# Tables that place the work on the x1 tiles, a share of it for GpSimd, and loads by halves

## The diff under test

Tables STATS, MAKE and TURN now say in which quarter each x tile has its statistics, its normalisation and its turning. VectorE makes tiles 0 to 3, 6 and 7, ScalarE makes 4 and 5, and GpSimd makes 8 to 15. The weight folds before quarter 0 are two and not three, and the later ones have other quarters; their PSUM copies are divided otherwise between ScalarE and VectorE. The first two x tiles are loaded in two halves, and VectorE no longer waits for the constants ahead of the first statistics; ScalarE runs one Ln ahead of the first root. Residual tiles 2 to 15 are loaded on GpSimd's queue. Tiles of `h2` are loaded in two halves, the first as soon as 32 of the 64 matmuls on the earlier tile are done. The declarations of new semaphores are left out here.

```diff
--- before.py
+++ after.py
@@ -32,7 +32,16 @@
 LAST = {p: max(s for s, (q, _) in enumerate(STEPS) if q == p) for p in range(8)}
-TURN = [-1, -1, -1, -1, 3, 5, 6, 7, 8, 10, 12, 14, 16, 18, 20, 22]
+
+STATS = {4: 3, 5: 5, 6: 6, 7: 7, 8: 8, 9: 8, 10: 12, 11: 12, 12: 16, 13: 16, 14: 20, 15: 20}
+MAKE = {4: 4, 5: 6, 6: 7, 7: 7, 8: 9, 9: 10, 10: 13, 11: 14, 12: 17, 13: 18, 14: 21, 15: 22}
+TURN = {4: 5, 5: 7, 6: 7, 7: 7, 8: 10, 9: 11, 10: 14, 11: 15, 12: 18, 13: 19, 14: 22, 15: 23}
+BY_DVE = (0, 1, 2, 3, 6, 7)
+BY_GPSIMD = range(8, NT)
+
+
+def tiles_at(table, z):
+    return [t for t in sorted(table) if table[t] == z]
 def aux_jobs():
@@ -40,16 +49,22 @@
     mid = {z: [] for z in range(-1, 4 * NS)}
     end = {z: [] for z in range(-1, 4 * NS)}
-    for t, c in ((0, 0), (1, 1), (2, 2), (3, None)):
-        end[-1] += [("t", t, 0), ("t", t, 1)]
-        if c is not None:
-            end[-1] += [("w", c, j) for j in range(4)]
-    for z, c in ((0, 3), (1, 4), (2, 5), (3, 6), (4, 7), (28, 8), (29, 9), (30, 10), (31, 11)):
+    for kind, c in (("t", 0), ("t", 1), ("t", 2), ("w", 0), ("t", 3), ("w", 1)):
+        end[-1] += [(kind, c, j) for j in range(2 if kind == "t" else 4)]
+    for z, c in ((0, 2), (1, 3), (28, 8), (29, 9), (30, 10), (31, 11)):
         mid[z] += [("w", c, 0), ("w", c, 1)]
         end[z] += [("w", c, 2), ("w", c, 3)]
+    end[2] += [("w", 4, 0), ("w", 4, 1)]
+    mid[3] += [("w", 4, 2), ("w", 4, 3)]
+    mid[3] += [("w", 5, 0), ("w", 5, 1)]
+    end[3] += [("w", 5, 2), ("w", 5, 3)]
+    end[4] += [("w", 6, 0), ("w", 6, 1)]
+    mid[5] += [("w", 6, 2), ("w", 6, 3)]
+    end[5] += [("w", 7, j) for j in range(4)]
     for t in range(4, NT):
-        mid[TURN[t]].append(("t", t, 0))
-        end[TURN[t]].append(("t", t, 1))
+        late = t in (6, 7)
+        (end if late else mid)[TURN[t]].append(("t", t, 0))
+        (mid if t == 5 else end)[TURN[t]].append(("t", t, 1))
     for p in range(2, 7):
         for j in range(4):
             s = 8 + 4 * (p - 2) + j
@@ -67,7 +82,11 @@
 def on_act(job):
     kind, c, j = job
-    return kind == "t" or (kind == "w" and c < 2) or (kind == "w" and j % 2 == 0) or (kind == "o" and j % 2 == 1)
+    if kind == "t":
+        return (c, j) not in ((3, 1), (7, 1))
+    if kind == "w":
+        return j < 3 if c == 0 else j < 2 if c < 12 else j % 2 == 0
+    return j % 2 == 1
 def evac_count(a, act):
@@ -468,6 +489,7 @@
                     if tt == 0:
                         a = FILL_NO[("t", 4 * g + 3, 1)]
                         pe.wait_ge(s_auxA, evac_count(a, True))
+                        pe.wait_ge(s_auxD, evac_count(a, False))
                         folded(4 * p + 1)
                     if tt == 2:
                         folded(4 * p + 3)
@@ -576,33 +598,41 @@
                         pe.wait_ge(s_fc, v - 5)
                     else:
                         pe.wait_ge(s_f3, v - 53)
-                pe.wait_ge(s_hl[HB[v]], DMA * HN[v])
                 for m in range(NM):
+                    if m % 32 == 0:
+                        pe.wait_ge(s_hl[HB[v]][m // 32], DMA * HN[v])
                     if v == 0 and m == 60:
                         pe.wait_ge(s_hb, DMA)
                     h = pe.matmul(bank(fbank(v)), h2t[HB[v]][:, m, :], wp[q % 2][:, m, :],
                                   start=(m == 0), stop=(m == NM - 1))
+                    if m == 31:
+                        h.then_inc(s_pm, 1)
                 h.then_inc(s_pf, 1)
                 if rms_due(v) is not None:
                     rms_sum(rms_due(v))
         def vector_program(ve):
             def stats_x(t):
-                ve.wait_ge(s_x[t % NX], DMA * (t // NX + 1))
+                if t < 2:
+                    ve.wait_ge(s_xh[t], DMA)
+                else:
+                    ve.wait_ge(s_x[t % NX], DMA * (t // NX + 1))
                 for i in range(4):
+                    if t < 2 and i == 2:
+                        ve.wait_ge(s_x[t], DMA)
                     ve.bn_stats(st_x[:, 6 * i:6 * i + 6], xin[t % NX][:, i * T:(i + 1) * T]).then_inc(s_bn, 1)
                 ve.wait_ge(s_bn, 4 * (t + 1))
-                if 2 <= t < 6:
+                if t >= 2:
                     ve.wait_ge(s_srs, t - 1)
-                    ve.wait_ge(s_x1, t - 1)
-                elif t >= 6:
-                    ve.wait_ge(s_snm, t - 5)
+                    if t - 2 in BY_DVE or t - 2 in BY_GPSIMD:
+                        ve.wait_ge(s_x1, t - 1)
+                    else:
+                        ve.wait_ge(s_snm, sum(u not in BY_DVE for u in range(t - 1)))
                 ve.bn_aggr(mv_x[t % 2], st_x).then_inc(s_mv, 1)
                 ve.wait_ge(s_mv, t + 1)
                 ve.tensor_scalar(nm_x[t % 2], mv_x[t % 2][:, 0:1], -1.0, None, op0=ALU.mult).then_inc(s_st, 1)
-            def x1_first(t):
-
+            def x1_dve(t):
                 ve.wait_ge(s_srs, t + 1)
                 if t >= 2:
                     ve.wait_ge(s_aux, FILL_NO[("t", t - 2, 1)] + 1)
@@ -618,11 +648,14 @@
                 ve.wait_ge(s_aux, a + 1)
                 if kind == "w":
                     p, i = divmod(c, 4)
-                    if j == 1 and p >= 2:
+                    if p >= 2:
                         ve.wait_ge(s_mm, 4 * (LAST[p - 2] + 1))
                     dst = wf[p % 2][:, 4 * j:4 * j + 4, :].rearrange("p k (m r h e) -> p k m r h e", m=2, r=2, h=2)
                     src = bank(b).rearrange("p (k r e) -> p k r e", k=4, r=2)
                     ve.tensor_copy(dst[:, :, i // 2, :, i % 2, :], src).then_inc(s_auxD, 1)
+                elif kind == "t":
+                    g, tl = divmod(c, 4)
+                    ve.tensor_copy(x1T[:, g, 8 * j:8 * j + 8, tl * P:(tl + 1) * P], turn_view(b, j)).then_inc(s_auxD, 1)
                 else:
                     o = 4 * c + j
                     if o >= 4:
@@ -676,20 +709,20 @@
                 h.then_inc(s_val, 1)
             ve.memset(carry[:, :], 0.0).then_inc(s_car, 1)
-            ve.wait_ge(s_const, 2 * DMA)
             for t in range(4):
                 stats_x(t)
-                if t:
-                    x1_first(t - 1)
-            x1_first(3)
+                x1_dve(t)
+            ve.wait_ge(s_const, 2 * DMA)
             for job in JOBS[-1]:
                 aux_evac(job)
             for s in range(NS):
                 for tt in range(4):
                     z = 4 * s + tt
-                    for t in range(4, NT):
-                        if TURN[t] - 2 == z:
-                            stats_x(t)
+                    for t in tiles_at(STATS, z):
+                        stats_x(t)
+                    for t in tiles_at(MAKE, z):
+                        if t in BY_DVE:
+                            x1_dve(t)
                     for job in MID[z]:
                         aux_evac(job)
                     if tt == 1:
@@ -778,7 +811,10 @@
                     ve.wait_ge(s_yl, t)
                 ve.bn_aggr(mv_y, st_y[t % 2]).then_inc(s_ym, 1)
                 ve.wait_ge(s_yr, t + 1)
-                ve.wait_ge(s_xr[t % 2], DMA * (t // 2 + 1))
+                if t < 2:
+                    ve.wait_ge(s_xr[t], DMA)
+                else:
+                    ve.wait_ge(s_xg[t % 2], DMA * (t // 2))
                 if t == 0:
                     ve.wait_ge(s_nq, NS)
                     ve.wait_ge(s_rq, NS)
@@ -919,7 +955,7 @@
                 x1_root(t)
                 se.wait_ge(s_srs, t + 1)
                 se.activation(nr_x, nm_x[t % 2], AF.Copy, scale=rs_x[t % 2]).then_inc(s_snm, 1)
-                se.wait_ge(s_snm, t - 3)
+                se.wait_ge(s_snm, sum(u not in BY_DVE for u in range(t + 1)))
                 if t >= 2:
                     se.wait_ge(s_aux, FILL_NO[("t", t - 2, 1)] + 1)
                 se.activation(x1b[t % 2], xin[t % NX], AF.Identity, bias=nr_x, scale=rs_x[t % 2]).then_inc(s_x1, 1)
@@ -936,7 +972,7 @@
                     se.copy(x1T[:, g, 8 * j:8 * j + 8, tl * P:(tl + 1) * P], turn_view(b, j)).then_inc(s_auxA, 1)
                 elif kind == "w":
                     p, i = divmod(c, 4)
-                    if j == 0 and p >= 2:
+                    if p >= 2:
                         se.wait_ge(s_mm, 4 * (LAST[p - 2] + 1))
                     dst = wf[p % 2][:, 4 * j:4 * j + 4, :].rearrange("p k (m r h e) -> p k m r h e", m=2, r=2, h=2)
                     src = bank(b).rearrange("p (k r e) -> p k r e", k=4, r=2)
@@ -967,17 +1003,23 @@
                 se.activation(rq, lnf, AF.Exp, scale=-0.5).then_inc(s_rq, 1)
             se.wait_ge(s_const, 2 * DMA)
+            se.activation(ln_x, eps_ln, AF.Ln).then_inc(s_warm, 1)
+            se.wait_ge(s_warm, 1)
             x1_root(0)
             x1_root(1)
             for job in JOBS[-1]:
                 aux_evac(job)
-                if job in (("t", 0, 1), ("t", 1, 1)):
-                    x1_root(job[1] + 2)
+                if job == ("t", 0, 1):
+                    x1_root(2)
+                elif job == ("t", 2, 1):
```

(86 more changed lines are left out.)

## What the kernel has to compute

```python
def _layernorm(x, eps=1e-5):
    m = mean(x); v = var(x)                      # over the last axis
    return (x - m) / sqrt(v + eps)

def attn(x, W_q, W_kv, W_o):                     # 16 heads of 128
    q  = (x @ W_q.T).reshape(B, S, 16, 128)
    kv = (x @ W_kv.T).reshape(B, S, 16, 128)
    qf, kvf = fft(q), fft(kv)                    # each divided by its L2 norm over the head
    kvf = cumsum(kvf, axis=1)                    # along the sequence
    return ifft(qf * kvf).real.reshape(B, S, D) @ W_o.T

def ffn(x, W_fc, W_proj):                        # ternary weights, groups of 64
    h = square(relu(x @ ternary(W_fc).T))
    return rms_norm(h) @ ternary(W_proj).T

# x: (8, 2048, 2048) f32; W_q, W_kv, W_o: 2048 x 2048; W_fc: 8192 x 2048; W_proj: 2048 x 8192
x = x + _layernorm(attn(_layernorm(x), W_q, W_kv, W_o))
x = x + _layernorm(ffn(_layernorm(x), W_fc, W_proj))
```

## Baseline

| | us |
|---|---|
| median of three runs | 2629.45 |
| profiled execution, its own time | 2635.16 |
| profiled execution, span of the slowest core | 2633.6 |
| span of the fastest core in it | 2615.9 |
| TensorE matmul busy | 2533.1 (96%) |
| VectorE busy | 1917.8 (73%) |
| ScalarE busy | 1171.1 (44%) |
| GpSimd busy | 116.1 (4%) |

### One profiled run, no edit

How to read it: one execution, slowest core, us unless ns; L and a number is a source line. 1 busy time by engine, 2 the same in 40 slices (tenths; PEclk the granted TensorE clock), 3 DMA queues, 4 the chain that set the end, 5 groups by cost and what they waited for, 6 DMA issues and landing times.

```text
span 2633.6 us, 36471 instructions; the slowest of 8 cores (2615.9 to 2633.6 us)
## 1 busy us (share of the span) xinstructions
PE 2533.1 (96%) x12139; PEld 1190.3 (45%) x12384; DVE 1917.8 (73%) x2212; ACT 1171.1 (44%) x1301; POOL 116.1 (4%) x212
## 2 busy tenths in 40 slices
PE   5789999999999999999999999999999999999998
PEld 3344444444444444444444444444444444444443
DVE  5666666665675777777777777778899888875555
ACT  4654444433345544444455444434445444432221
POOL 1000000000000000000000000000000000000000
PEclk9989999999999999999999999999999999999999
DMA  9405555145674444444444444567656766676999
GB/s 217 138 2 98 104 98 97 23 160 184 204 210 131 89 80 84 93 81 80 94 77 91 84 81 88 114 188 213 190 146 186 215 185 176 196 212 198 340 326 329
DMA packets 162278, 388.46 MB, mean 148 GB/s; under 512 B 35120, under 2 KB 109232, under 8 KB 144048
## 3 DMA queue, kind: packets, MB, share of 16 engines
q1 hardware_dynamic: 130096, 264.47, 30.6%
q0 software_dynamic: 32000, 121.65, 26.0%
HBM read 377.69 MB, written 94.37 MB: 179 GB/s over the span
## 4 chain that ended last, share of the span: by engine, by line
PE 66%; DMA 14%; DVE 9%; issue 4%; ACT 4%; SPq 3%; DVEq 0%; POOL 0%; ACTq 0%; another core or an unknown queue 0%; POOLq 0%
PE pall L553 33%; PE pall L477 15%; PE pall L583 14%; DMA regM<-h_scr 4%; DVE regM L859 3%; DMA regM<-x_scr 2%; SPq L1208 2%; DMA regA<-x_scr 2%; DVE gs L711 2%; DMA out<-regA 1%; PE pall L532 1%; DMA regM<-x_in 1%; DMA regB<-x_in 1%; ACT regM L1047 1%; PE pall L440 1%
## 5 line engine op out<-in xcount | busy, mean ns | idle before, releaser
L553 PE MATMUL pall<-regB,regM 128*128 128x512 bf16 x4011 | 890.7, 380 | 4.5
L553 PEld LDWEIGHTS pall<-regB,regM 128*128 128x128 bf16 x4096 | 401.2, 98 | 470.4 <-issue 2.3
L477 PE MATMUL pall<-regA,regM 128*128 128x512 bf16 x1993 | 477.5, 384 | 11.1 <-ACT regA L936 8.7
L711 DVE TENSOR_REDUCE gs<-regM 128x128 f32<-128x2048 bf16 (+1 forms) x128 | 466.4, 3644 | 0.1
L583 PE MATMUL pall<-regA,regM 128*128 128x512 bf16 x2008 | 442.3, 379 | 8.6 <-DMA regM<-h_scr 6.4
L1065 ACT ACTIVATE regM<-pall 128x512 bf16<-128x512 f32 x256 | 152.6, 597 | 434.6 <-PE pall L553 431.5
L583 PE MATMUL pall<-regB,regM 128*128 128x512 bf16 x1506 | 332.1, 379 | 5.7 <-DMA regM<-h_scr 4.2
L583 PEld LDWEIGHTS pall<-regA,regM 128*128 128x128 bf16 x2048 | 199.9, 98 | 247.9 <-issue 9.7
L477 PEld LDWEIGHTS pall<-regA,regM 128*128 128x128 bf16 x2048 | 197.2, 99 | 226.6 <-issue 17.2
L1011 ACT ACTIVATE regM<-regM 128x2048 bf16<-128x2048 bf16 x128 | 244.2, 1908 | 69.0 <-DVE regB L751 27.6
L823 DVE TENSOR_TENSOR regM<-regM 128x512 bf16<-128x512 bf16 x256 | 107.9, 422 | 197.2 <-ACT regM L1065 196.8
(11 more groups left out here) (103 smaller groups left out, 1807.9 us busy)
## 6 DMA issues: line engine op xcount, KB each, us to landing
regM<-h_scr SPq DMA_DIRECT2D x49, 2048.0 KB, 9.6
regM<-wfc POOLq DMA_DIRECT2D x64, 512.0 KB, 5.9
regM<-wproj POOLq DMA_DIRECT2D x64, 512.0 KB, 6.4
h_scr<-regM SPq DMA_DIRECT2D x31, 1024.0 KB, 5.1
regB<-x_in SPq DMA_DIRECT2D x16, 1024.0 KB, 14.0
regM<-x_in SPq DMA_DIRECT2D x16, 1024.0 KB, 9.7
x_scr<-regM SPq DMA_DIRECT2D x16, 1024.0 KB, 8.0
regA<-h_scr SPq DMA_DIRECT2D x8, 2048.0 KB, 23.2
```

The source lines that it names most:

```text
L477: h = pe.matmul(bank(tt), wf[p % 2][:, k, tt * P:(tt + 1) * P], x1T[:, g, k, :], start=(k == 0), stop=(k == 15))
L553: h = pe.matmul(bank((n + 4) % 6), tern[m % 3][:, k, :], x3T[:, k, g * T:(g + 1) * T], start=(k == 0), stop=(k == 15))
L711: ve.tensor_reduce(gs[i % 2][:, 0:w], traw[i % 3].rearrange("p (j n) -> p n j", n=w), axis=AX.X, op=ALU.add, apply_absolute_value=True).th ...
```

## On the chip

The kernel needs nearly the same time, 0.46% more.

The changed kernel took 2646.64 us (median of six runs) beside 2636.27 us for the kernel before. The ratio is 1.0046, with a 95% interval of 1.0031 to 1.0061. The ratios in this document leave out executions in which part of the chip ran with a lower clock, so the medians agree with them only roughly. The profiled execution took 2645.79 us, with a span of 2643.6 us on its slowest core.

The account below looks back on a forecast made before the run. The prediction took TensorE to bound the kernel nearly everywhere, so gains come from its waits and lowered clock. Its terms, 3 + 12 + 3 + 3 + 4 + 5 = 30 us, led from 2629 to about 2600 us, range 2582 to 2617.

Parts of the forecast that it names:

- GpSimd is idle there and gets them a quarter or more ahead of their turning: I credit 12.: After the start: TensorE's four waits for tiles that ScalarE makes, 14.0 us in all, lose 12 us.
- a slow GpSimd: Steps where GpSimd makes tile pairs: at ten times VectorE's 1.35 us, time near 2650 us; slower by over 0.5%: chance 0.04.
- That places in the new tables remove the waits: Same 12 us credit: tiles made a quarter or more ahead of turning end most of TensorE's 14.0 us of waits.
- A first tile some 6 us earlier, credited with 3 us: Kernel start: TensorE's 18.7 us wait for the first normalised tile shortens; 3 us credited because the DMA engines are busy.
- 3 us for the turned tiles ahead of a step: Ahead of a step: waits of 8.7 us for turned tiles lose perhaps 3; tiles 6 and 7 still turn before quarter 8.
- The clock giving back 3 us: Stretch with granted clock 0.90 over 41.09 us of work: costs about 4 us, some 3 return with gaps closed.
- 4 us for the residual loads on GpSimd's queue: Output projection: residual loads leave SyncE's queue, where stores and turned loads stood ahead, saving 4 of 5.8 us.
- 5 us for `h2` by halves: Last product: h2 loads start half a tile earlier, saving 5 of 10.6 us, as DMA traffic fills the last slices.

## Afterwards

### Why the prediction was wrong

The forecast was 2600 us (2582 to 2617) from 2629 us, a gain of about 30 us. Measured was a loss of 0.46%, 2646.64 us beside 2636.27 us. The main cause is one term: moving the normalisation of x tiles 8 to 15 to GpSimd. With that alone taken back, ScalarE making the tiles and all else of the change kept, the kernel took 2626.98 us, a ratio of 0.9967 to the kernel before. The stretch in which those tiles are made (quarters 8 to 24 of the projection) took 83.5 us before, 100.7 us with the change and 83.1 us with the tiles back on ScalarE.

- **"GpSimd is idle there and gets them a quarter or more ahead of their turning: I credit 12."** This step, on the tiles 8 to 15, failed, and turned into a loss of 17.2 us. A tile took 7.36 us on GpSimd beside 2.09 us on ScalarE. The tables put its making one to one and a half quarters before its turning, and a quarter took 5.2 us before (83.5 / 16); in the trace of the slowest core it was less still. The tables take the tiles in pairs. The root that GpSimd scales a tile with was there, for the first of each pair (8, 10, 12, 14), only 2.5 to 3.6 us before TensorE was ready to turn the tile, and for three of the four the statistics on VectorE had ended just 0.8 us before that root. The second of a pair had 9.2 to 10.9 us, but GpSimd was still at work on the first. TensorE waited 23.0 us for GpSimd's tiles where it had waited 14.0 us for ScalarE's. The prediction named a slow GpSimd as its risk, but priced it only at ten times VectorE's 1.35 us; 5.5 times was enough, because what counts is the time between the root of each tile and its turning (7.36 us of work against 2.5 to 3.6), not whether two tiles fit into a step of four quarters.
- **What no step spoke of: GpSimd's work holds VectorE.** While an operation of GpSimd ran, VectorE's copies of one row (two in each step of the projection) lasted 7.2 us in place of 0.42 us, four times. With ScalarE making the tiles and GpSimd doing the same operation into a place that nobody reads, the stage took 96.4 us, 13.3 us more than with GpSimd idle; without the row copies it took 86.5 us. The Trainium skill, "SBUF — State Buffer", section "Who interferes with whom", says that a VectorE copy in a two-port mode and a GpSimd operation share a pair of ports, and that the second to issue fully blocks. The trace agrees: a held copy was issued 0.55 us behind the start of GpSimd's operation and ended 0.3 us behind its end.
- **How the two share the loss.** Without the row copies but with GpSimd's tiles the stage still took 98.0 us, and the waits for GpSimd's tiles on core 0 were 18.5 us in place of 24.3. With the tiles' statistics and making one or two quarters earlier those waits fell to 8.5 us, and 24.9 us of waits for a held VectorE came in; the stage took 105.3 us. In the kernel before, with its old tables and only the making of tiles 8 to 15 moved to GpSimd, the stage took 114.7 us, and all of TensorE's waits on core 0 were for GpSimd. Held copies without late tiles cost 9.9 us (96.4 beside 86.5), late tiles without held copies 11.5 us (98.0 beside 86.5), and to cure one alone gives little back. No run leaves the copies out with GpSimd idle, so the split between the two is less firm than the whole.
- **That places in the new tables remove the waits**, which the same term took for granted. Even with ScalarE's tiles the stage gained nothing (83.1 beside 83.5 us). As a mean of the cores the waits for its tiles fell from 13.2 to 7.3 us, but 6.3 us of waits for halves that are turned in the last quarter ahead of a step took their place.
- **A first tile some 6 us earlier, credited with 3 us, and 3 us for the turned tiles ahead of a step.** Neither came as time. The first turning began 3.7 us earlier (14.2 in place of 17.8 us, mean of the cores), but quarter 0 ended only 0.5 us earlier and quarter 8 0.2 us later. On the slowest core TensorE's first wait fell from 18.7 to 13.6 us, and five further waits for VectorE's tiles made 23.7 us of it. The waits ahead of a step for turned halves fell there from 8.7 to 5.3 us, and 5.0 us of waits for folded weights that VectorE copies came in. Most of the first 60 us is full of transfers, as the DMA share of core 6, the slowest, shows (0.91 after and 0.88 before in the first 30 us; below after, then before, from 30 to 60 us: busy us of the engines, then clock, DMA share, GB/s):

```profile
30.00:60.00 30.00, 25.24 (x158) 14.20 (x161) 10.31 (x20) 11.06 (x21) 2.54 (x6) 0.94 0.98 219
```

```profile
30.00:60.00 30.00, 22.87 (x178) 13.26 (x182) 12.36 (x23) 17.62 (x28) 2.65 (x5) 0.94 1.02 224
```

  That the transfers set this stage is argued from these shares; no run tested it.
- **The clock giving back 3 us.** It did not: with longer waits the granted clock of the slowest core from 100 to 150 us went from 0.90 to 0.86. Of the 17.2 us that quarters 8 to 24 lost, 14.1 us are longer waits of TensorE (27.3 in place of 13.2 us, mean of the cores); the other 3.1 us fit the lower clock, an argument and not a measurement.
- **4 us for the residual loads on GpSimd's queue and 5 us for `h2` by halves.** Both were right in size. The output projection took 3.4 us less and the last product 4.2 us less (means of the cores). For `h2` the mechanism is shown too: the waits for it, 10.6 us before on the slowest core, are gone, and the last product took 887.1 us in every kernel that loads `h2` by halves, 891.3 us in the two that don't. For the residual loads it is less firm. TensorE's waits that these loads were to cut (for VectorE's sums with the residual) fell from 5.9 to 3.6 us as a mean of the cores, but rose from 5.8 to 7.9 us on the slowest; and no run took these loads back alone. The part behind the last matmul grew by 1.7 us.

The terms as measured are +0.2 + 17.2 - 3.4 - 4.2 + 1.7, with -0.2 in each of the two stretches between. That is 11.1 us, and rounding apart the 11.0 us by which the mean span of the cores grew.

### What to carry to other kernels

An idle engine is not a free one. Before work is moved to GpSimd, its own time for that operation has to be measured and set against the time between its input and each use, read from the trace and not from the tables. Then one asks which instructions of VectorE run at the same time: in these traces copies and casts were held until GpSimd's operation ended, even one of two elements. A cheap test is to run the operation on GpSimd beside the old kernel, with a result that nobody reads. When a wait is taken from one engine's list, the next run's list of waits shows whether it went or only changed its name.

### What the runs showed of the hardware that was not expected

- GpSimd's subtraction and multiplication of 128 x 2048 elements, f32 to bf16, took 7.2 to 7.5 us in the changed kernel, VectorE's 1.35 us and ScalarE's 2.09 us.
- Held until GpSimd's operation ended: copies of 1 x 1024 bf16 (7.2 us in place of 0.42), a cast of 128 x 2 elements (6.96 us in place of 0.17), and copies of odd length (7.1 us). Not held: statistics of 512 elements (0.68 us) and an operation on 128 x 1 elements (0.15 us).
- Odd length was tried because a length of that kind was thought to keep a copy out of the two-port mode. The Trainium skill, "VectorE: DVE Perf Modes", section "What auto-detection actually checks", asks for outer dimensions that are even or equal in source and destination; the pieces of 511 elements here are equal in length in both, and the trace agrees, since they were held.
- Sums and products of two bf16 tiles that started in the first part of GpSimd's operation were all released at about the same point of it. In the changed kernel a sum was held for 2.61 us and ended 4.9 us into it; with GpSimd in the kernel before, one that started earlier was held for 3.5 us and ended 4.9 us into it too; with the earlier tiles the held products ended 5.2 us into it. The next ones ran at their normal 0.68 and 0.69 us in the last 2.4 us of its record, and two scans that started there, in the kernel with the earlier tiles, took their normal 1.3 us each. A product that stood behind a held cast ended with the cast. The Trainium skill, "SBUF — State Buffer", section "SBUF: two separate sides", says that of a GpSimd operation that reads SBUF and an instruction of VectorE with two inputs there the one that starts first has the shared ports for the whole instruction, and the other fully blocks. That they contend agrees with these traces; for "the whole instruction" the measurement differs, or the record of GpSimd's operation goes on after its last read. No run here tells these apart.
- GpSimd can be the one that is delayed: in the kernel before with GpSimd making the tiles, four of its operations lasted 8.6 to 9.0 us in place of 7.2. Each of the four had started 0.3 to 0.7 us behind the first of two scans of VectorE, which together took their normal 2.46 us.
